# Five gather slots in three aggregation passes, an earlier gather in the last norm, and a slot table stored by partition

## The chip, the cores and the metric

The kernel runs on one core of a Trainium2 chip. The metric is the device time of one execution in microseconds (us), lower is better. The engines are named as in the profile: PE (TensorE, matmul), DVE (VectorE), ACT (ScalarE), POOL (GpSimd), SP (SyncE, which only issues DMAs here).

## The reference, cut to what matters

Four graph layers follow each other on 10,000 nodes of 512 features (fp32) with 5,000 edges sorted by destination, each in the form `x = x + layer(relu(layernorm(x)))`. What they share is a sum over the edges that end in a node.

```
h = jnp.maximum(_layernorm(x), 0.0); x = x + _L0_gnn_ref(h, edge_index, edge_attr, ...)  # edge and node MLPs
h = jnp.maximum(_layernorm(x), 0.0); x = x + _L1_gnn_ref(h, W, b, gamma, beta, edge_index)
...
def _L1_gnn_ref(...):
    for l in range(3):
        h = x @ W[l].T
        agg = segment_sum(h[src] * norm[:, None], dst, N) + b[l]      # src, dst with self loops
        x = relu(gamma[l] * (agg - mean) * rsqrt(var + eps) + beta[l]) # mean, var over all nodes
def _L2_gnn_ref(...):   # three layers: h = segment_sum((h @ W)[row] * norm, col) + b, relu between
def _L3_gnn_ref(...):   # concat(h, segment_sum(h[src], dst) / degree) @ W + b, relu
```

## The kernel before, in words

Nodes lie in 79 tiles of 128 (the last one partly filled), edges in 40 tiles of 125. The order of work on each engine is written out by hand, one Python function for each engine and stage (`agg_pool`, `agg_vector`, `agg_tensor` and so on), and semaphores tie the engines together.

**Edge sums.** Since the edges are sorted, each node tile has at most 128 incoming edges, one per slot. At the start the kernel counts for each edge its rank among those of its destination tile, and POOL scatters one 16-byte row per edge (source row, edge row, node within the tile) into `slots_dram`, a table of 80 x 128 rows in DRAM that was filled with "no edge" before (`setup_sync_late`, line 391: `slot_table<-empty`). It is read back into SBUF during the edge stage (`table_sync`). From then on a sum over edges of tile t is: POOL gathers up to 128 rows of the `table` in DRAM by an indirect DMA into a slot of the ring `rr` (`wide_gather`, through `take`, line 605), DVE builds a 128x128 selection matrix (`select`, line 1353), PE multiplies both (`summed`, line 1362, two passes for fp32, into `yps`), and DVE adds the result to the node's own row (`mix`, line 1369). Rows without an edge have an index beyond the table and are not fetched.

**Stages.** (0) the edge MLP; at its start SP issues all loads in one queue, line 391 among them, and behind it the weights `W2` (line 654, `w_raw<-in_L_gnn_W`), while POOL gathers the rows of edge group 1 (`edge_gather`) and DVE takes their statistics (line 729, `ln_st<-rows`). (1) the node MLP. (2) three aggregation passes A0, A1, A2 of the second layer, with dense stages D1 and D2 between them. In a pass PE does for each tile `summed`, then turns tile t-1 (line 620), ACT copies it back (line 1449) and scales the node's own row (line 1435), and DVE does `select`, `mix` and `bn_stats` (line 1460). In A0 the node's own rows are loaded from DRAM as well, five tiles ahead (`kept<-table`, line 1417). (3) the stages G1 to G3. (4) G4, the last norm with the sum of the third layer: `summed`, `mix`, layer norm statistics on DVE (lines 1061, 1065, 1069), the power -1/2 and the shift on POOL (`ln_pow` line 1073, `ln_shift` line 1077), the norm on ACT into `tb`, and a store of it. (5) the last layer, edges and nodes.

**The ring.** `rr` has three slots everywhere. Gather t waits until the sum of tile t-3 has read its slot. In G4 the gathers stand in POOL's program between the powers and shifts. DVE's order in G4 matters below: `mix` of tile t comes first, then the moments of tile t-1.

Of the kernel before, what the change touches and what calls it, by code (L numbers as in the profile page):

```python
# [12 lines left out]
P = 128  # L13
SLOTS = 128
EPS = 1e-5
FAR = 1 << 20
EXP_MAX = 20.0


def build(nc, a, out):  # L20
# [29 lines left out]
    with ExitStack() as ctx:  # L50
# [59 lines left out]
        def chunks(w):  # L110
            return w.rearrange("(c p) d -> p c d", p=P)
# [134 lines left out]
        z_area.close()  # L246
        kz_hi = sb("kz_hi", [P, 2, D], F32R)
        kz_lo = sb("kz_lo", [P, 2, D], F32R)
        rr = sb("rr", [P, 3, D])
        sel = sb("sel", [P, 2, P])  # L250
        tb = sb("tb", [P, 2, D])
        b_row = sb("b_row", [P, D])
        st_k = sb("st_k", [P, 2, 6])
        mv_k = sb("mv_k", [P, 2, 2])
# [22 lines left out]
            plan("E", name, total)  # L277
        plan_ring("E", "mput", ET, 2)
        for w_, n_ in (("W1", WC), ("W2", KC), ("W3b", KC), ("W3a", KC), ("W4", KC)):
            if w_ == "W1":  # L280
                plan(w_, "wide_wl", 32)
            else:
                plan(w_, "wl", 16)
            plan(w_, "whi", n_)
            plan(w_, "wlo", n_)
# [21 lines left out]
        plan_ring("N", "ntput", NT, 2)  # L307

        for p_ in ("A0", "A1", "A2"):
            plan_ring(p_, "kg", NT, 3)  # L310
            if p_ == "A0":
                plan_ring(p_, "kown", NT, 5)
            for name, total in (("ksel", NT), ("ks", NT), ("kscale", NT), ("kmix", NT), ("kt", NT), ("kev", NT),
                                ("kst", KC * (NQ + 1)), ("bn", KC + 6), ("bnp", 1), ("bnl", 48), ("zeroed", 1)):
                plan(p_, name, total)
# [71 lines left out]
        def setup_sync_late(sp):  # L387
            sp.dma_start(b1_col[:, :], column(a[L0 + "b1"]), allow_slow_non_contiguous=True).then_inc(s_bias, 16)
            sp.dma_start(b2_col[:, :], column(a[L0 + "b2"]), allow_slow_non_contiguous=True).then_inc(s_bias, 16)
            sp.wait_ge(s_memset, 8)  # L390
            sp.dma_start(slots_dram.rearrange("(a p) c -> p a c", p=P), empty[:, :, :]).then_inc(s_empty, 16)

        def setup_vector(dve):
            dve.wait_ge(s_const, 7)
# [71 lines left out]
        def positions_vector(dve):  # L466
            dve.wait_ge(s_rank, N_RANK)
            dve.tensor_scalar(over[:, :], rank[:, :], float(SLOTS), float(FAR), ALU.is_ge, ALU.mult).then_inc(s_pos, 1)
            dve.scalar_tensor_tensor(out=rank[:, :], in0=tile_f[:, :], scalar=float(P), in1=rank[:, :],
                                     op0=ALU.mult, op1=ALU.add).then_inc(s_pos, 1)  # L470
            dve.wait_ge(s_pos, 6)
            dve.tensor_tensor(position[:, :], rank[:, :], over[:, :], ALU.add).then_inc(s_pos, 1)
            dve.wait_ge(s_memset, 5)
            dve.tensor_scalar(src_a[:, :], src_col[:, :], float(GA), None, ALU.add).then_inc(s_pos, 1)
            dve.tensor_scalar(src_b[:, :], src_col[:, :], float(GB), None, ALU.add).then_inc(s_pos, 1)
            dve.tensor_copy(payload[:, :, 1], edge_row[:, :]).then_inc(s_pos, 1)
            dve.tensor_copy(payload[:, :, 2], node_i[:, :]).then_inc(s_pos, 1)
            dve.tensor_copy(payload[:, :, 3], node_i[:, :]).then_inc(s_pos, 1)
            dve.wait_ge(s_pos, 8)
            dve.tensor_copy(payload[:, :, 0], src_a[:, :]).then_inc(s_pos, 1)  # L480
            dve.tensor_scalar(deg1[:, :], degree[:, :], 1.0, None, ALU.add).then_inc(s_dinv, 1)
            dve.tensor_scalar(rdeg[:, :], degree[:, :], 1.0, None, ALU.max).then_inc(s_dinv, 1)
            dve.wait_ge(s_dinv, 2)
            dve.reciprocal(rdeg[:, :], rdeg[:, :]).then_inc(s_dinv, 1)
            dve.wait_ge(s_count, 1)
            dve.tensor_scalar(many[:, :], yps[0][:, 0:NTT], float(SLOTS), None, ALU.is_gt).then_inc(s_dinv, 1)
# [14 lines left out]

        def table_sync(sp):
            sp.wait_ge(s_put, 16 * ET)
            sp.dma_start(slots[:, :, :], slots_dram.rearrange("(a p) c -> p a c", p=P)).then_inc(s_slots, 16)

        def table_vector(dve):
            dve.wait_ge(s_inv, 1)
# [138 lines left out]
        def edge_sync(sp):  # L646
# [11 lines left out]
            for g in range(2, EG + 2):  # L658
# [8 lines left out]
                    table_sync(sp)  # L667
                if g == EG + 1:
                    sp.wait_ge(*at("Et", WC * EG - 1))
                    sp.dma_start(rows[:, 12:16, :], chunks(a[L0 + "W4"])).then_inc(S("W4wl"), 16)  # L670
                    sp.wait_ge(*at("W3awhi", KC))
                    sp.wait_ge(*at("W3awlo", KC))
                    sp.dma_start(w_raw[:, :, :], chunks(a[L1 + "W"][0])).then_inc(S("B0wl"), 16)
# [264 lines left out]
        def edge_scalar(act):  # L938
# [403 lines left out]
        def group(q):  # L1342
            return slice(4 * q, min(4 * q + 4, NT))

        def wide_gather(pool, p_, t, n, end, col):
            if t >= 3:
                pool.wait_ge(*at(p_ + ("kt" if p_ == "SE" else "ks"), t - 2))
            take(pool, rr[:, t % 3, :], table[0:end, :], col[:, t:t + 1]).then_inc(S(f"{p_}kg{t % 3}"), 16)

        def select(dve, p_, t):  # L1350
            if t >= 2:
# [3 lines left out]

        def summed(pe, p_, t, evicted):

            pe.wait_ge(*at_dma(p_ + "kg", t, 3))
            pe.wait_ge(*at(p_ + "ksel", t + 1))
            if t >= 2:  # L1360
                pe.wait_ge(*at(p_ + evicted, t - 1))
            pe.matmul(yps[t % 2][:, :], sel[:, t % 2, :], rr[:, t % 3, :], start=True, stop=True)\  # L1362
                .then_inc(S(p_ + "ks"), 1)

        def mix(dve, p_, t):
# [53 lines left out]
        def agg_pool(pool, l, is_crowded):  # L1419
            p_ = f"A{l}"  # L1420
            if l > 0:
                landed(pool, f"D{l}kput4", NT, 4)
            else:
                pool.memset(rr[:, :, :], 0.0).then_inc(S("A0zeroed"), 1)
                pool.wait_ge(*at("A0zeroed", 1))
            spill_pool(pool, 1 + l, GB, src_a, rr, is_crowded)
            for t in range(NT):
                wide_gather(pool, p_, t, NT, GB, slot_src)
            pool.wait_ge(*at(p_ + "bn", KC + 1))
            pool.tensor_tensor(bn_rs[:, :], bn_rs[:, :], minus_half[:, 0:KC], ALU.pow).then_inc(S(p_ + "bnp"), 1)  # L1430

# [267 lines left out]
        def gcn_pool(pool, p_, is_crowded):  # L1699
# [3 lines left out]
            spill_pool(pool, sp, end, spill_col, rr, is_crowded)  # L1703
            for t in range(-3, NT):
                if t + 3 < NT:
                    wide_gather(pool, p_, t + 3, NT, end, col)
                if p_ == "G3" and t >= 0:
                    if t == 0:
                        pool.wait_ge(*at("G3brow", 16))
# [63 lines left out]
        def last_norm_pool(pool, is_crowded):  # L1773
            landed(pool, "G3kput", NT, 2)
            spill_pool(pool, 6, GB, src_a, rr, is_crowded)
            for t in range(-2, NT):
                if t + 2 < NT:
                    wide_gather(pool, "G4", t + 2, NT, GB, slot_src)
                if t >= 0:
                    i = t % 2  # L1780
                    ln_pow(pool, "G4pow_k", "G4ln_k", t, rs_k[:, t:t + 1], mv_k[:, i, 1:2])
# [44 lines left out]
        def sage_edge_pool(pool):  # L1826
            landed(pool, "G4kput", NT, 2)
            for k in range(ET):
                wide_gather(pool, "SE", k, ET, GB + NR, src_b)

        def sage_edge_scalar(act):
            landed(act, "G4kput", NT, 2)
# [36 lines left out]
        def sage_node_pool(pool, is_crowded):  # L1869
            landed(pool, "SEkput", ET, 2)  # L1870
            spill_pool(pool, 7, GA, edge_row, rr, is_crowded)
            for t in range(NT):
                wide_gather(pool, "F", t, NT, GA, slot_edge)

        def sage_h(act, t):
            if t >= 2:
# [173 lines left out]
```

## Time and profile before

| | |
|---|---|
| median of 3 runs | 4255.72 us (4252.32 to 4256.78) |
| the profiled execution's own time | 4258.97 us |
| its span | 4257.3 us |
| PE busy | 88% |
| DVE, ACT, POOL busy | 64%, 47%, 35% |

The span is what the rows below are taken from. A row of the timeline gives start, length, engine, line, operation and, in brackets, how long the engine had been idle and what ended that. In a row of the windows the columns are: stretch and its length, busy time and number of instructions of PE, PE's weight load, DVE, ACT, POOL, then the granted TensorE clock (1 is full speed), the mean busy share of the DMA engines (it can pass 1 when two queues have packets open on one engine) and GB/s. For a gather the length is that of POOL's instruction; the data lands later.

### The profile page before, as it was taken

To read this page: it belongs to the slowest core of one execution; us is meant where nothing else is said; L and a number is where in the kernel's file an instruction comes from. 1 tells how busy PE (TensorE), PEld (TensorE's weight loads), DVE (VectorE), ACT (ScalarE), POOL (GpSimd) and SP (SyncE) were. 2 spreads that over 40 slices of the span, in tenths; PEclk is the share of its full clock that TensorE was granted. 3 is DMA by queue.
4 is the path that set the end of the run, shared out by engine and by line. 5 is a ranking of instruction groups with operands and counts; after the bars stand their busy time and mean duration, and the time that the engine had idled before them with its cause. 6 is when DMAs were issued, how large, how long until landed. Compare 5 with 4: busy or idle time off the path is not lost.

```text
span 4257.3 us, 50240 instructions
## 1 busy us (share of the span) xinstructions
PE 3749.3 (88%) x16481; PEld 2775.7 (65%) x16481; DVE 2728.3 (64%) x5366; ACT 1999.3 (47%) x3200; POOL 1507.9 (35%) x1787
## 2 busy tenths in 40 slices
PE   5899977999999977898799889999999964469999
PEld 4677765777777743785487468867767731137777
DVE  6655645999999957546744877755556643322776
ACT  3566664556556645445544667632222221123332
POOL 3342104656556534004300522222245544432222
PEclk8999988999999999999999999999999975569999
DMA  6133323222222255122122246633345532234222
GB/s 106 56 112 106 92 73 101 87 87 87 87 89 91 80 151 171 75 97 87 57 97 103 74 152 221 216 105 98 99 141 161 165 119 93 91 124 141 98 97 93
DMA packets 282997, 466.52 MB, mean 110 GB/s; under 512 B 84970, under 2 KB 84970, under 8 KB 282738
## 3 DMA queue, kind: packets, MB, share of 16 engines
q1 hardware_dynamic: 221298, 349.85, 25.0%
q0 software_dynamic: 61440, 113.43, 10.2%
q8 instruction: 137, 2.24, 0.2%
q14 instruction: 122, 1.00, 0.1%
HBM read 298.20 MB, written 248.79 MB: 128 GB/s over the span
## 4 chain that ended last, share of the span: by engine, by line
PE 72%; DMA 11%; issue 6%; DVE 5%; ACT 4%; POOL 2%; POOLq 0%; SPq 0%; DVEq 0%; ACTq 0%
PE acc L613 16%; PE acc L615 16%; PE acc L614 16%; DMA rr<-table,slot_src 9%; PE yps L1362 9%; PE tps L620 6%; PE acc L1310 2%; DMA w_raw<-in_L_gnn_W 1%; PE yps L620 1%; PE acc L620 1%; PE acc L790 1%; PE acc L792 1%; PE acc L791 1%; PE yps L829 1%; ACT e_buf L892 1%
## 5 line engine op out<-in xcount | busy, mean ns | idle before, releaser
L1362 PE MATMUL yps<-rr,sel 128*128 128x512 f32 x1106 | 679.6, 701 | 304.8 <-DMA rr<-table,slot_src 282.5
L613 PE MATMUL acc<-w_hi,kz_lo 128*128 128x512 f32 x2056 | 840.4, 409 | 29.7 <-DVE kz_lo L1379 27.8
L615 PE MATMUL acc<-w_hi,kz_hi 128*128 128x512 f32 x2056 | 809.1, 394 | 0.0
L614 PE MATMUL acc<-w_lo,kz_hi 128*128 128x512 f32 x2056 | 804.3, 391 | 0.0
L605 POOL DMA_INDIRECT rr<-table,slot_src x395 | 409.3, 1036 | 955.1 <-issue 558.1
L1369 DVE SCALAR_TENSOR_TENSOR kept<-yps,dinv,kept 128x512 f32<-128x512 f32 x474 | 355.6, 750 | 573.2 <-PE yps L1362 571.4
L1384 ACT ACTIVATE kz_hi<-tps 128x512 fp32r<-128x512 f32 x356 | 212.6, 598 | 847.4 <-PE tps L620 847.4
L1362 PEld LDWEIGHTS yps<-rr,sel 128*128 128x128 f32 x1106 | 203.5, 210 | 498.1 <-DMA rr<-table,slot_src 456.8
L613 PEld LDWEIGHTS acc<-w_hi,kz_lo 128*128 128x128 f32 x2056 | 389.4, 189 | 100.3 <-issue 27.4
L615 PEld LDWEIGHTS acc<-w_hi,kz_hi 128*128 128x128 f32 x2056 | 388.1, 189 | 87.0
L614 PEld LDWEIGHTS acc<-w_lo,kz_hi 128*128 128x128 f32 x2056 | 390.5, 190 | 72.3 <-issue 0.2
L620 PEld LDWEIGHTS tps<-ident,kept 128*128 128x128 f32 x1580 | 199.0, 142 | 212.0 <-issue 178.7
L1379 DVE TENSOR_TENSOR kz_lo<-tps,kz_hi 128x512 fp32r<-128x512 f32 x198 | 137.0, 692 | 263.9 <-ACT kz_hi L1384 263.9
L1073 POOL TENSOR_TENSOR ln_rs<-ln_mv,minus_half 128x1 f32<-128x1 f32 x237 | 131.5, 555 | 465.0 <-DVE ln_mv L1069 464.9
L1379 DVE TENSOR_TENSOR kz_lo<-kept,kz_hi 128x512 fp32r<-128x512 f32 x158 | 109.4, 692 | 226.5 <-ACT kz_hi L1384 226.5
L620 PE MATMUL tps<-ident,kept 128*128 128x128 f32 x1580 | 239.7, 275 | 1.2 <-DVE kept L1369 1.2
L1449 ACT ACTIVATE kept<-tps 128x512 f32<-128x512 f32 x237 | 141.5, 597 | 180.0 <-PE tps L620 178.4
L1073 POOL TENSOR_TENSOR rs_k<-mv_k,minus_half 128x1 f32<-128x1 f32 x158 | 87.6, 555 | 361.2 <-DVE mv_k L1069 359.3
L1384 ACT ACTIVATE kz_hi<-kept 128x512 fp32r<-128x512 f32 x158 | 99.8, 632 | 222.7 <-PE acc L615 222.7
L1353 DVE TENSOR_SCALAR sel<-iota_row,slot_node 128x128 f32<-128x128 f32 x553 | 198.3, 361 | 6.3 <-DMA table<-tb_buf 6.3
L1518 ACT ACTIVATE kept<-kept,bn_bias,bn_scale 128x512 f32<-128x512 f32 (+1 forms) x240 | 190.6, 799 | 24.9 <-DVE bn_bias L1499 24.9
L1791 ACT ACTIVATE tb<-kept,nb_k,rs_k 128x512 f32<-128x512 f32 x79 | 64.2, 813 | 268.6 <-POOL nb_k L1077 268.6
(242 smaller groups left out, 8269.9 us busy)
## 6 DMA issues: line engine op xcount, KB each, us to landing
table<-tb SPq DMA_DIRECT2D x356, 256.0 KB, 3.2
table<-kept SPq DMA_DIRECT2D x158, 256.0 KB, 2.0
x_d<-y_buf SPq DMA_DIRECT2D x79, 256.0 KB, 3.4
table<-tb_buf SPq DMA_DIRECT2D x79, 256.0 KB, 3.5
kept<-table SPq DMA_DIRECT2D x79, 256.0 KB, 3.9
rr<-x_d SPq DMA_DIRECT2D x79, 256.0 KB, 2.9
x_d<-kept SPq DMA_DIRECT2D x79, 256.0 KB, 3.2
x_in<-x_d SPq DMA_DIRECT2D x79, 256.0 KB, 2.9
```

Of the source, the lines that this page charges most:

```text
L605: return pool.indirect_dma_start(dest, None, table[:, :], bass.IndirectOffsetOnAxis(ap=col, axis=0), bounds_check=table.shape[0] - 1, oob_ ...
L613: pe.matmul(y, lo[:, cs], wh[:, w_at + c, :], start=open_ and c == 0, stop=False)
L614: pe.matmul(y, hi[:, cs], wl[:, w_at + c, :], start=False, stop=False)
L615: last = pe.matmul(y, hi[:, cs], wh[:, w_at + c, :], start=False, stop=close and c == KC - 1)
L620: last = pe.transpose(bank[:, c * P:(c + 1) * P], source[:, c * P:(c + 1) * P], ident[:, :])
L1073: pool.tensor_tensor(rs, var, minus_half[:, 0:1], ALU.pow).then_inc(S(key), 1)
L1353: dve.tensor_scalar(sel[:, t % 2, :], iota_row[:, :], slot_node[:, t:t + 1], None, ALU.is_equal)\
L1362: pe.matmul(yps[t % 2][:, :], sel[:, t % 2, :], rr[:, t % 3, :], start=True, stop=True)\
L1369: dve.scalar_tensor_tensor(out=kept[:, t, :], in0=yps[t % 2][:, :], scalar=dinv[:, t:t + 1], in1=kept[:, t, :], op0=ALU.mult, op1=ALU.add) ...
L1379: dve.tensor_tensor(lo, source, hi.bitcast(F32), ALU.subtract).then_inc(S(p_ + "kzlo"), 1)
L1384: nc.scalar.activation(kz_hi[:, t % 2, :], source, func).then_inc(S(p_ + "kzhi"), 1)
L1518: nc.scalar.activation(r, r, ACT.Relu, scale=bn_scale[:, c:c + 1], bias=bn_bias[:, c:c + 1])\
```

## The change

Three things, and what they need. (1) In A0, A1 and A2 the gathers go into `rr5` with five slots, laid over `rr` and `tb` (which moved next to each other; `tb` is not used in those passes), with five semaphores. Gather t now waits for the sum of tile t-5. (2) In G4 POOL issues gather t+3, not t+2, ahead of the power of tile t. (3) The slot table is stored with the rank as the slow index (row = rank x 80 + tile, before tile x 128 + rank), so that each partition's 80 rows of 16 bytes are one contiguous piece of 1280 bytes in the fill and in the read back. `FAR` doubles to keep unused rows out of the table, one wait on DVE orders the ranks' update, and the load of `W4` counts on another semaphore.

```diff
-FAR = 1 << 20
+FAR = 1 << 21
...
+        rows_area = ExitStack()
+        rr5 = sb("rr5", [P, 5, D], F32, rows_area)
+        rows_area.close()
         rr = sb("rr", [P, 3, D])
+        tb = sb("tb", [P, 2, D])
         sel = sb("sel", [P, 2, P])
-        tb = sb("tb", [P, 2, D])
...
         for p_ in ("A0", "A1", "A2"):
-            plan_ring(p_, "kg", NT, 3)
+            plan_ring(p_, "kg", NT, 5)
...
-            sp.dma_start(slots_dram.rearrange("(a p) c -> p a c", p=P), empty[:, :, :]).then_inc(s_empty, 16)
+            sp.dma_start(slots_dram.rearrange("(p a) c -> p a c", p=P), empty[:, :, :]).then_inc(s_empty, 16)
...
-            dve.scalar_tensor_tensor(out=rank[:, :], in0=tile_f[:, :], scalar=float(P), in1=rank[:, :],
+            dve.wait_ge(s_pos, 5)
+            dve.scalar_tensor_tensor(out=rank[:, :], in0=rank[:, :], scalar=float(NTT), in1=tile_f[:, :],
...
-            sp.dma_start(slots[:, :, :], slots_dram.rearrange("(a p) c -> p a c", p=P)).then_inc(s_slots, 16)
+            sp.dma_start(slots[:, :, :], slots_dram.rearrange("(p a) c -> p a c", p=P)).then_inc(s_slots, 16)
...
+        def agg_gather(pool, p_, t):
+            if t >= 5:
+                pool.wait_ge(*at(p_ + "ks", t - 4))
+            take(pool, rr5[:, t % 5, :], table[0:GB, :], slot_src[:, t:t + 1]).then_inc(S(f"{p_}kg{t % 5}"), 16)
...
-            pe.matmul(yps[t % 2][:, :], sel[:, t % 2, :], rr[:, t % 3, :], start=True, stop=True)\
+            pe.matmul(yps[t % 2][:, :], sel[:, t % 2, :], rr5[:, t % 5, :] if agg else rr[:, t % 3, :],
+                      start=True, stop=True)\
...
-                pool.memset(rr[:, :, :], 0.0).then_inc(S("A0zeroed"), 1)
+                pool.memset(rr5[:, :, :], 0.0).then_inc(S("A0zeroed"), 1)
...
-                wide_gather(pool, p_, t, NT, GB, slot_src)
+                agg_gather(pool, p_, t)
...
         def last_norm_pool(pool, is_crowded):
...
-            for t in range(-2, NT):
-                if t + 2 < NT:
-                    wide_gather(pool, "G4", t + 2, NT, GB, slot_src)
+            for t in range(-3, NT):
+                if t + 3 < NT:
+                    wide_gather(pool, "G4", t + 3, GB, slot_src)
```

POOL's program at the start of G4, before. `w2mm` is the semaphore that counts the sums, `lnst` the statistics, `lnpow` powers and shifts:

```order
1167 L605 DMA rr<-table,slot_src 128x512 x3
1168 L1073 TENSOR_TENSOR rs_k<-mv_k,minus_half 128x1 [waits lnst]
1169 L1077 TENSOR_SCALAR nb_k<-mv_k,rs_k 128x1 [waits lnpow]
1170 L605 DMA rr<-table,slot_src 128x512 [waits w2mm]
1171 L1073 TENSOR_TENSOR rs_k<-mv_k,minus_half 128x1 [waits lnst]
1172 L1077 TENSOR_SCALAR nb_k<-mv_k,rs_k 128x1 [waits lnpow]
```

The same place with the change:

```order
1167 L609 DMA rr<-table,slot_src 128x512 x3
1168 L609 DMA rr<-table,slot_src 128x512 [waits w2mm]
1169 L1077 TENSOR_TENSOR rs_k<-mv_k,minus_half 128x1 [waits lnst]
1170 L1081 TENSOR_SCALAR nb_k<-mv_k,rs_k 128x1 [waits lnpow]
1171 L609 DMA rr<-table,slot_src 128x512 [waits w2mm]
1172 L1077 TENSOR_TENSOR rs_k<-mv_k,minus_half 128x1 [waits lnst]
1173 L1081 TENSOR_SCALAR nb_k<-mv_k,rs_k 128x1 [waits lnpow]
```

One gather more stands ahead of the first power; everywhere else the three kinds alternate as before, with gathers one tile further ahead.

PE's program at the start of A0, before. `mg0` to `mg2` are the semaphores of the ring's slots, `v2` counts `mix`:

```order
5726 L1362 MATMUL yps<-rr,sel 128x512 [waits sel,mg0]
5727 L1362 MATMUL yps<-rr,sel 128x512 [waits sel,mg1]
...
5730 L1362 MATMUL yps<-rr,sel 128x512 [waits v2,sel,mg2]
...
5733 L1362 MATMUL yps<-rr,sel 128x512 [waits v2,sel,mg0]
...
5736 L1362 MATMUL yps<-rr,sel 128x512 [waits v2,sel,mg1]
```

And with the change, where five slots follow each other (the name's number is left out, so `rr5` reads `rr`):

```order
5726 L1372 MATMUL yps<-rr,sel 128x512 [waits sel,mg0]
5727 L1372 MATMUL yps<-rr,sel 128x512 [waits sel,mg1]
...
5730 L1372 MATMUL yps<-rr,sel 128x512 [waits v2,sel,mg2]
...
5733 L1372 MATMUL yps<-rr,sel 128x512 [waits v2,sel,mg3]
...
5736 L1372 MATMUL yps<-rr,sel 128x512 [waits v2,sel,mg4]
```

PE's order is the same; only the slot that each sum waits for differs.

## Rows read from the trace of the kernel before

**Rows 1.** Page, part 4: shares of the chain that ended last, by line

```profile
PE acc L613 16%; PE acc L615 16%; PE acc L614 16%; DMA rr<-table,slot_src 9%; PE yps L1362 9%; PE tps L620 6%; PE acc L1310 2%; DMA w_raw<-in_L_gnn_W 1%; PE yps L620 1%; PE acc L620 1%; PE acc L790 1%; PE acc L792 1%; PE acc L791 1%; PE yps L829 1%; ACT e_buf L892 1%
```

**Rows 2.** Windows: the passes A0, A1, A2, the stage G4, and a short stretch

```profile
1528.00:1707.00 179.00, 126.56 (x487) 66.52 (x488) 120.21 (x231) 96.63 (x161) 79.38 (x79) 0.95 0.62 179
1942.00:2092.00 150.00, 123.94 (x486) 65.89 (x486) 118.37 (x230) 95.93 (x160) 79.38 (x79) 0.96 0.28 76
2328.00:2474.00 146.00, 121.69 (x471) 63.58 (x471) 119.26 (x231) 96.11 (x161) 80.38 (x79) 0.97 0.28 78
3446.00:3777.00 331.00, 158.16 (x154) 38.89 (x154) 131.18 (x387) 63.96 (x80) 148.39 (x231) 0.53 0.29 94
...
8.00:16.00 8.00, 0.00 (x0) 0.00 (x0) 2.85 (x7) 0.06 (x1) 4.99 (x5) 1.00 1.05 325
```

**Rows 3.** The chain in order of time: first sums of A0, A1, G4, last sum of G4

```profile
1534.65 2.09 PE yps L1362 x2
...
1947.00 3.78 PE yps L1362 x4
...
3451.25 3.80 PE yps L1362 x4
...
3777.05 4.11 PE yps L1362 x4
```

**Rows 4.** Timeline of pass A1, rows of POOL

```profile
2053.20 1.00 POOL L605 DMA_INDIRECT rr<-table,slot_src  x1 [1.13 <-PE yps L1362]
...
2058.29 1.01 POOL L605 DMA_INDIRECT rr<-table,slot_src  x1 [1.02 <-PE yps L1362]
...
2067.53 0.99 POOL L605 DMA_INDIRECT rr<-table,slot_src  x1 [0.31 <-issue]
2068.83 1.00 POOL L605 DMA_INDIRECT rr<-table,slot_src  x1 [0.30 <-issue]
```

**Rows 5.** The same timeline, rows of DVE and PE

```profile
2059.20 0.75 DVE L1369 SCALAR_TENSOR_TENSOR kept<-yps,dinv,kept 128x512 f32<-128x512 f32 x1
...
2060.65 0.75 DVE L1369 SCALAR_TENSOR_TENSOR kept<-yps,dinv,kept 128x512 f32<-128x512 f32 x1
...
2061.61 1.12 PE L1362 MATMUL yps<-rr,sel 128*128 128x512 f32 x2 [0.57 <-DMA rr<-table,slot_src]
```

**Rows 6.** Timeline of G4: one round of its loop

```profile
3600.85 2.08 PE L1362 MATMUL yps<-rr,sel 128*128 128x512 f32 x2 [0.70 <-DMA rr<-table,slot_src]
...
3602.97 0.75 DVE L1369 SCALAR_TENSOR_TENSOR kept<-yps,dinv,kept 128x512 f32<-128x512 f32 x1 [1.11 <-PE yps L1362]
...
3604.13 0.56 POOL L1073 TENSOR_TENSOR rs_k<-mv_k,minus_half 128x1 f32<-128x1 f32 x1 [0.32 <-DVE mv_k L1069]
...
3605.50 1.09 POOL L605 DMA_INDIRECT rr<-table,slot_src  x1 [0.45 <-issue]
...
3609.36 2.08 PE L1362 MATMUL yps<-rr,sel 128*128 128x512 f32 x2 [0.68 <-DMA rr<-table,slot_src]
```

**Rows 7.** Timeline of G4's start, POOL: two gathers with power and shift between

```profile
3457.61 1.13 POOL L605 DMA_INDIRECT rr<-table,slot_src  x1 [0.46 <-issue]
...
3460.18 1.09 POOL L605 DMA_INDIRECT rr<-table,slot_src  x1 [0.46 <-issue]
```

**Rows 8.** Timeline of the kernel's start

```profile
24.52 26.37 SPq L654 DMA_DIRECT2D w_raw<-in_L_gnn_W  x1
...
46.11 0.69 DVE L729 BATCH_NORM_STATS2 ln_st<-rows 128x6 f32<-128x512 f32 x1 [15.70 <-DMA rows<-in_x,src_g]
...
58.29 2.19 ACT L929 ACTIVATE wc_hi<-w_raw 128x512 fp32r<-128x512 f32 x4 [6.97 <-DMA w_raw<-in_L_gnn_W]
```

**Rows 9.** DMA issues: count, KB each, us to landing

```profile
slot_table<-empty SPq DMA_DIRECT2D x1, 160.0 KB, 30.5
slots<-slot_table SPq DMA_DIRECT2D x1, 160.0 KB, 14.7
```

**Rows 10.** Timeline of the start of A0, POOL

```profile
1526.43 1.38 POOL L1424 MEMSET rr<- 128x1536 f32 x1 [12.30 <-DMA table<-tb_buf]
```

More of the change, by code:

```diff
@@ L279, in build @@
         for w_, n_ in (("W1", WC), ("W2", KC), ("W3b", KC), ("W3a", KC), ("W4", KC)):
-            if w_ == "W1":
-                plan(w_, "wide_wl", 32)
+            if w_ in ("W1", "W4"):
+                plan(w_, "wide_wl", 32 if w_ == "W1" else 16)
             else:
@@ L669, in edge_sync @@
                     sp.wait_ge(*at("Et", WC * EG - 1))
-                    sp.dma_start(rows[:, 12:16, :], chunks(a[L0 + "W4"])).then_inc(S("W4wl"), 16)
+                    sp.dma_start(rows[:, 12:16, :], chunks(a[L0 + "W4"])).then_inc(S("W4wide_wl"), 16)
                     sp.wait_ge(*at("W3awhi", KC))
@@ L980, in edge_scalar @@
                         edge_z_scalar(act, g + 1, j - 2)
-            act.wait_ge(*at("W4wl", 16))
+            act.wait_ge(*at("W4wide_wl", 16))
             for c in range(KC):
@@ L1343, in group, with wide_gather @@
             return slice(4 * q, min(4 * q + 4, NT))
-        def wide_gather(pool, p_, t, n, end, col):
+        def wide_gather(pool, p_, t, end, col):
             if t >= 3:
@@ L1356, in summed @@
         def summed(pe, p_, t, evicted):
-            pe.wait_ge(*at_dma(p_ + "kg", t, 3))
+            agg = p_ in ("A0", "A1", "A2")
+            pe.wait_ge(*at_dma(p_ + "kg", t, 5 if agg else 3))
             pe.wait_ge(*at(p_ + "ksel", t + 1))
@@ L1705, in gcn_pool @@
                 if t + 3 < NT:
-                    wide_gather(pool, p_, t + 3, NT, end, col)
+                    wide_gather(pool, p_, t + 3, end, col)
                 if p_ == "G3" and t >= 0:
@@ L1828, in sage_edge_pool @@
             for k in range(ET):
-                wide_gather(pool, "SE", k, ET, GB + NR, src_b)
+                wide_gather(pool, "SE", k, GB + NR, src_b)
         def sage_edge_scalar(act):
@@ L1872, in sage_node_pool @@
             for t in range(NT):
-                wide_gather(pool, "F", t, NT, GA, slot_edge)
+                wide_gather(pool, "F", t, GA, slot_edge)
         def sage_h(act, t):
```

## The prediction

> **What bounds the kernel now.** I read the chain that ended last first, since it says on which stages time can be won. Three quarters of it are matmuls of the dense stages, which this change leaves alone, but 9% (some 400 us) is waiting for a gather into `rr` [rows 1]. The windows by stage then say where. In the three passes PE is busy 126.56 of 179.00, 123.94 of 150.00 and 121.69 of 146.00 us; DVE is at 67 to 82%, POOL at about half, the DMA engines at 0.62 in A0 and 0.28 in A1 and A2. In G4 every engine is below half, DMA stands at 0.29 and the granted clock is 0.53, the lower of its two levels for nearly the whole stage [rows 2]. So no engine and no queue is full in these stages: they wait for latency. The timeline says which loop. In A1 a sum waits 0.57 us for its gather [rows 5], while the gather's issue waits 1.02 to 1.13 us for a sum [rows 4]: each waits for the other, the sign of a ring that is too short. Three gathers later the same place comes round, 2053.20 to 2058.29, so 5.09 us for 3 tiles, 1.70 us a tile [rows 4].
>
> **Term 1, the passes.** With five slots the same loop of about 5.1 us serves five tiles, 1.02 us each, so it no longer binds. What is late next? DVE: where no gather was late, two `mix` start 2059.20 and 2060.65, 1.45 us apart, with `bn_stats` and `select` filling the time between [rows 5]. POOL: with nothing to wait for, gathers start 2067.53 and 2068.83, 1.30 us apart [rows 4]. DVE's 1.45 is the floor; I take 1.50 for the small misses that are left.
>
> A1: 150.00 us, of which 5.0 are before its first sum (1947.00) [rows 2, 3]. The other 145 us are 1.84 a tile over 79 tiles, 0.14 above the steady 1.70, or 11 us of irregular places (weights of the next layer turned and split, late issues of POOL). Weights stay, late issues should vanish under the deeper ring: I keep half, 5.5. After: 5.0 + 79 x 1.50 + 5.5 = 129. Saved 21. A2: 146.00, with the same fill 141, 1.785 a tile, so 6.7 irregular, 3.5 kept: 5.0 + 118.5 + 3.5 = 127. Saved 19. The ends of the range for both: no better than 1.65 a tile (saved 9 and 7), or 1.45 with nothing irregular (30 and 26).
>
> A0 also loads its own rows, 179 GB/s in all at share 0.62 [rows 2]. Per tile that is 179 x 2.27 us = 406 KB. At 1.50 us it would need 270 GB/s; the stretch at 8 to 16 us moved 325 [rows 2], so it fits, but nearer to full than elsewhere, and a gather will land later. I take 1.58. Its first sum comes 6.7 us after the window's start [rows 3]: 6.7 + 79 x 1.58 + 5 = 136.5, saved 42. Ends: 1.48 and 2 irregular (saved 53); 1.85 and 5 (saved 21). Clearing five slots instead of three takes 1.38 x 5/3 = 2.30 us [rows 10], and the first gather waits for it: 0.9 us lost. Term for A0: 41.
>
> **Term 2, G4.** One round goes: sum starts 3600.85; `mix` 3602.97; only behind it, in DVE's order, come the moments of the tile before, so its power starts 3604.13 and its shift behind; then the gather two tiles on, 3605.50; its sum starts 3609.36 [rows 6]. 8.51 us for two tiles, 4.26 a tile. With the change the gather behind that shift is the one three tiles on. The chain is the same, link by link, and the same length, but carries three tiles: 8.51 / 3 = 2.84 us. The new gather stands between the same shift and power as the old one, so no power gets later; its wait for its slot's sum is always over, since that sum came before the `mix` on which the shift hangs.
>
> What is late next is POOL itself: with gather, power and shift back to back it needs 3457.61 to 3460.18, 2.57 us a tile [rows 7]. Between 2.84 and 2.57 the clock decides. The sum takes 2.08 us at the lower level and 1.12 at the upper [rows 5, 6]. Now PE stands idle for most of half the stage (158.16 busy of 331.00, clock 0.53); at 2.84 us a tile it would be 73% busy at the lower level, about what A0 shows (71%), where the clock is 0.95 [rows 2]. So I expect it to rise. Then the chain is 8.51 - 0.96 = 7.55, or 2.52 a tile, and POOL's 2.57 binds. I take 2.65, nearer to POOL's floor. From first sum to last start is 3451.25 to about 3779.1 (two sums stand in the last row, 2.05 each), 327.9 us for 78 steps [rows 3]; after, 78 x 2.65 = 206.7. Saved 121; 106 if the clock stays low, 127 at the floor. The store of a tile through `tb` takes part only if it needs over 5.1 us for two tiles, and nothing there comes near (share 0.29 [rows 2]).
>
> **Term 3, the start.** The fill of the slot table is 160 KB in 10,240 pieces of 16 bytes and lands 30.5 us after issue [rows 9], some 5 GB/s. Behind it on SP's queue stands `W2`, whose issue alone takes 26.37 us. Beside it POOL's gathers of group 1 crawl: DVE is idle 15.70 us for the first, until 46.11. Then ACT is idle 6.97 us for `W2`, until 58.29 [rows 8]. With 128 pieces of 1280 bytes both waits should go. DVE has the work that sets this stretch, so I count its 15.7, and of ACT's wait only 1.3, since DVE had work of its own meanwhile: 17. Ends: 10 (PE has queued work that covers the first part) and 22.7 (both waits in full). What comes after the stretch is a chain of the same links and starts that much earlier. The read back (14.7 us [rows 9]) lies in the middle of the edge stage and its reader comes much later: nothing. The scatter's rows go to other addresses, the same number of 16-byte writes; they too are read much later: nothing. The added DVE wait is part of that hidden work.
>
> **Sum.** 17 + 41 + 21 + 19 + 121 = 219. 4257.3 - 219 = 4038 us of span. The profiled execution's own time lies 1.7 us above its span, and 3.3 above the median of the three runs; the forecast is 4039 us. A measurement of this kernel tells about 0.2%, 8.5 us, from no change.
>
> **A rule weighed against the trace.** In pass A1 POOL's gather instruction takes 1.00 us beside a DVE that is busy four fifths of the time, in G4 1.09 [rows 2, 4, 6]. The Trainium skill, in SBUF — State Buffer, "SBUF: two separate sides", says that GpSimd, which writes the descriptors of its own DMAs, is locked out while VectorE runs an operation in a mode that takes the port they share. It gives 3.1 us for a DMA of 0.62 us under such an operation; by that figure the passes would need some 3.4 us a tile (an estimate from that page) and lose over 300 us. By the row, at 1.00 us, they gain. The change packs gathers and DVE work closer than any stretch of this trace, which is why it stays a rival.
>
> **Rivals.** (a) *As above*: the passes at DVE's pace, G4 at POOL's, the start free. 4039 us. With all terms at their good ends it is 4001, with all at their bad ends 4107; since they hardly fall together, its own range is 4007 to 4075. Chance 0.73. (b) *The passes stay bound by the gathers.* If gathers in flight share something that serves one after another, five in flight only land later. For it: in A0, where share is 0.62, tiles take longer than in A1. Against it: A1 has the DMA engines at 0.28 and gathers 1.3 us apart [rows 2, 4]. Then only G4 and the start gain: 4257 - 121 - 17 = 4119. Chance 0.11. (c) *The clock stays low in G4 and A0 is held by its own loads*: 4257 - 17 - 20 - 21 - 19 - 106 = 4074. For it: G4 has been at the lower level throughout. Chance 0.09. (d) *The change in G4 does nothing*, because three gathers in flight there find another gate (store, slot, POOL): 4.2 us a tile stay, 4257 - 98 = 4159. Against it: the first three gathers of the stage are already issued together. Chance 0.05. (e) *Slower: each gather instruction stretches.* POOL writes for each gather in the time of the instruction; if DVE's work holds it up by e us, the passes go at 1.30 + e and G4 at 2.57 + e. With 79 tiles and now 2.18, 1.84, 1.785 and 4.2 us, the gain 79 x (10.0 - 6.47 - 4e) + 17 is gone at e = 0.94, a gather of 1.94 us instead of 1.00. At e = 1.05 it is 4257 + 36 = 4293. Against it: the gathers of these groups take 0.99 to 1.13 us [rows 4, 6, 7]. Chance 0.02.
>
> **How the numbers follow.** The likeliest is (a), 4039 us. From 4007 to 4110 the range holds nearly all of (a) and (c) and the mild half of (b). Faster by over 0.2% in all but (e) and a combination of (b) and (d): 0.97. Within: 0.01. Slower: 0.02.
>
> **What would show it.** In the profile after: windows of A0, A1, A2 of about 136, 129 and 127 us, DVE there above 90% and the waits of POOL for a sum nearly gone; `mix` every 1.45 to 1.50 us. G4 of about 210 us with gathers 2.57 to 2.84 apart, and a granted clock above 0.9 or, if (c), still 0.5. The fill landing in under 5 us, `ln_st` with no wait of 15 us, `W2` landing some 6 us after its issue. It is wrong if sums still wait for gathers in A1 while POOL does not wait (b), if a gather's instruction has grown (e), or if a queue that I took as idle, SP's in A0 above all, ends the waits.

## The result: 0.950 of the time before

The changed kernel took 4045.43 us (median of 4 runs, 4040.65 to 4046.62) against 4256.25 for the kernel before (4252.32 to 4261.99, 4 runs): ratio 0.9503, 95% interval 0.9492 to 0.9515. The forecast was 4039 us, so the total missed by 6 us. The single terms missed by more, in both directions: G4 gave 17 us less than forecast and the three passes 12 us more, so the nearness of the total is partly luck. One step was wrong: TensorE's clock in G4 did not rise. And the irregular places of the passes were priced too high.

The first gather of each stage marks where the time went (starts read from the timelines of both kernels, us; "length" is to the first gather of the next stage, with the dense stage between them):

| stage | before: start | length | after: start | length | difference | forecast |
|---|---|---|---|---|---|---|
| ahead of A0 | | 1528.79 | | 1512.04 | -16.8 | -17 and +0.9 |
| A0, D1 | 1528.79 | 414.0 | 1512.04 | 365.8 | -48.2 | -42 |
| A1, D2 | 1942.83 | 385.7 | 1877.83 | 361.0 | -24.7 | -21 |
| A2, G1 | 2328.56 | 454.7 | 2238.82 | 434.8 | -19.9 | -19 |
| G2 | 2783.25 | 332.1 | 2673.57 | 331.8 | -0.3 | 0 |
| G3 | 3115.32 | 331.4 | 3005.37 | 331.5 | +0.1 | 0 |
| G4 | 3446.71 | 341.4 | 3336.90 | 237.4 | -104.0 | -121 |
| SE, F to the end | 3788.15 | 469.2 | 3574.33 | 470.2 | +1.0 | 0 |

### The profile page after: what moved, and what is told of

It reads as the page before. It is cut to its first block, busy times and chain, and to the rows that moved or that the text cites. A ratio compares the mean times of both kernels' runs of the same rounds, so it can differ in the third digit from the quotient of the medians.

```text
span 4044.5 us, 50240 instructions
## 1 busy us (share of the span) xinstructions
PE 3721.0 (92%) x16481; PEld 2769.3 (68%) x16481; DVE 2709.5 (67%) x5366; ACT 2001.1 (49%) x3200; POOL 1508.8 (37%) x1787
## 2 busy tenths in 40 slices
DMA packets 262774, 466.52 MB, mean 115 GB/s; under 512 B 64491, under 2 KB 64747, under 8 KB 262515
## 3 DMA queue, kind: packets, MB, share of 16 engines
q0 software_dynamic: 61440, 113.43, 10.3%
## 4 chain that ended last, share of the span: by engine, by line
PE 76%; DVE 7%; issue 5%; ACT 4%; DMA 4%; POOL 2%; POOLq 0%; DVEq 0%; ACTq 0%; SPq 0%
PE acc L617 17%; PE acc L619 17%; PE acc L618 17%; PE yps L1372 9%; PE tps L624 7%; DMA rr<-table,slot_src 3%; PE acc L1314 2%; DVE st_all L1471 1%; DVE kept L1380 1%; POOL rr L609 1%; PE yps L624 1%; PE acc L624 1%; ACT rows L755 1%; PE acc L794 1%; PE acc L796 1%
## 5 line engine op out<-in xcount | busy, mean ns | idle before, releaser
L1372 PE MATMUL yps<-rr,sel 128*128 128x512 f32 x1106 | 668.3, 691 | 131.5 <-DMA rr<-table,slot_src 110.4
L1446 ACT ACTIVATE kept<-kept,dinv 128x512 f32<-128x512 f32 x237 | 168.3, 713 | 27.9 <-DMA table<-kept 16.0
```

Of the source, the lines that this page charges most:

```text
L1372: pe.matmul(yps[t % 2][:, :], sel[:, t % 2, :], rr5[:, t % 5, :] if agg else rr[:, t % 3, :], start=True, stop=True)\
```

## The profile after

First the page: the chain that ended last (part 4, shares by engine, then by line), and from part 5 the sums' group (xcount, busy us, mean ns, idle us before them and what ended most of it).

```profile
span 4044.5 us, 50240 instructions
...
PE 76%; DVE 7%; issue 5%; ACT 4%; DMA 4%; POOL 2%; POOLq 0%; DVEq 0%; ACTq 0%; SPq 0%
PE acc L617 17%; PE acc L619 17%; PE acc L618 17%; PE yps L1372 9%; PE tps L624 7%; DMA rr<-table,slot_src 3%; PE acc L1314 2%; DVE st_all L1471 1%; DVE kept L1380 1%; POOL rr L609 1%; PE yps L624 1%; PE acc L624 1%; ACT rows L755 1%; PE acc L794 1%; PE acc L796 1%
...
L1372 PE MATMUL yps<-rr,sel 128*128 128x512 f32 x1106 | 668.3, 691 | 131.5 <-DMA rr<-table,slot_src 110.4
```

Waiting for a gather into `rr` fell from 9% of the chain to 3% [rows 1]. In its place DVE's `st_all` and `kept` appear, the two large operations of its round in the passes. Windows of the three passes, of G4, and of a stretch of A1 in which nothing is irregular (columns as in [rows 2]):

```profile
1511.00:1650.00 139.00, 118.66 (x490) 65.51 (x490) 121.51 (x253) 97.75 (x162) 79.32 (x81) 0.94 0.71 230
1878.00:2004.00 126.00, 116.73 (x490) 65.29 (x490) 114.31 (x233) 96.22 (x161) 78.92 (x79) 0.97 0.32 87
2239.00:2363.00 124.00, 116.61 (x473) 64.42 (x474) 113.02 (x231) 95.64 (x160) 79.82 (x79) 0.95 0.33 89
3337.00:3566.00 229.00, 158.32 (x157) 39.30 (x158) 131.75 (x389) 63.95 (x80) 148.45 (x231) 0.52 0.41 136
1920.00:1975.00 55.00, 54.54 (x229) 30.24 (x228) 55.00 (x115) 45.63 (x77) 36.91 (x37) 1.00 0.32 88
```

The counts are those of before; the same work stands in less time. In the stretch of 55 us DVE has no idle time at all. PE shows 54.54, but its matmuls overlap in these records, so that says less (two experiments below compare the two engines). The GB/s in A0 went from 179 to 230, the DMA share from 0.62 to 0.71 [rows 2]. What PE waited for gathers in A0, before (1528 to 1707) and after (1511 to 1650), as total, times and longest:

```profile
PE yps L1362 <- DMA rr<-table,slot_src: 51.6, 53, 11.2
...
PE yps L1372 <- DMA rr<-table,slot_src: 14.3, 5, 11.8
```

The longest of each, 11.2 and 11.8 us, comes from the idle time ahead of the pass; without it, 40 us became 2.5. In G4 the granted clock is 0.52: for nearly the whole stage still the lower of the two levels, 1.2 GHz.

A round of A1, DVE and POOL, to read beside [rows 4, 5]:

```profile
1929.52 0.75 DVE L1380 SCALAR_TENSOR_TENSOR kept<-yps,dinv,kept 128x512 f32<-128x512 f32 x1
...
1930.18 0.69 DVE L1471 BATCH_NORM_STATS2 st_all<-kept 128x6 f32<-128x512 f32 x1
1930.27 1.00 POOL L609 DMA_INDIRECT rr<-table,slot_src  x1 [0.45 <-issue]
...
1930.78 0.27 DVE L1362 TENSOR_SCALAR sel<-iota_row,slot_node 128x128 f32<-128x128 f32 x1
...
1930.96 0.75 DVE L1380 SCALAR_TENSOR_TENSOR kept<-yps,dinv,kept 128x512 f32<-128x512 f32 x1
```

Two `mix` start 1.44 us apart, with no bracket: DVE waits for nothing. And G4, the answer to [rows 6]:

```profile
3452.56 2.07 PE L1372 MATMUL yps<-rr,sel 128*128 128x512 f32 x2 [0.45 <-DMA rr<-table,slot_src]
...
3454.67 0.75 DVE L1380 SCALAR_TENSOR_TENSOR kept<-yps,dinv,kept 128x512 f32<-128x512 f32 x1 [0.85 <-PE yps L1372]
...
3455.55 2.08 PE L1372 MATMUL yps<-rr,sel 128*128 128x512 f32 x2 [0.93 <-DMA rr<-table,slot_src]
...
3455.91 0.55 POOL L1077 TENSOR_TENSOR rs_k<-mv_k,minus_half 128x1 f32<-128x1 f32 x1
...
3457.28 1.09 POOL L609 DMA_INDIRECT rr<-table,slot_src  x1 [0.45 <-issue]
...
3458.42 2.08 PE L1372 MATMUL yps<-rr,sel 128*128 128x512 f32 x2 [0.80 <-DMA rr<-table,slot_src]
...
3461.04 2.07 PE L1372 MATMUL yps<-rr,sel 128*128 128x512 f32 x2 [0.54 <-DMA rr<-table,slot_src]
```

The sum that follows from the gather at 3457.28 is the last of this piece. So the round is sum 3452.56, `mix` 3454.67, power 3455.91, gather 3457.28, sum 3461.04: 8.48 us, where it was 8.51, and it now carries three tiles, 2.83 us each. All of G4 (sums from 3342.29 to 3565.24, 78 steps) goes at 2.86.

The start, in rows to set beside [rows 8 to 10] (DMA issues, then the timeline):

```profile
slot_table<-empty SPq DMA_DIRECT2D x1, 160.0 KB, 1.9
slots<-slot_table SPq DMA_DIRECT2D x1, 160.0 KB, 10.3
```

```profile
24.24 0.43 SPq L658 DMA_DIRECT2D w_raw<-in_L_gnn_W  x1
...
30.63 0.69 DVE L733 BATCH_NORM_STATS2 ln_st<-rows 128x6 f32<-128x512 f32 x1 [0.44 <-DMA rows<-in_x,src_g]
...
40.86 2.18 ACT L933 ACTIVATE wc_hi<-w_raw 128x512 fp32r<-128x512 f32 x4
...
1508.83 2.23 POOL L1435 MEMSET rr<- 128x2560 f32 x1 [12.30 <-DMA table<-tb_buf]
```

The fill lands in 1.9 us, `W2` is issued in 0.43 us instead of 26.37, DVE's wait of 15.70 us is 0.44, and ACT's of 6.97 is gone: its row of `wc_hi` starts 17.4 us earlier than before [rows 8]. The memset grew by 0.85 us.

## Experiments

The first three each do one part of the change alone.

**Ring only.** The kernel before with five slots in A0, A1 and A2:

```diff
-            plan_ring(p_, "kg", NT, 3)
+            plan_ring(p_, "kg", NT, 5)
...
-                wide_gather(pool, p_, t, NT, GB, slot_src)
+                agg_gather(pool, p_, t)
```

> Five gather slots in the three passes, with the last norm's gather and the slot table as before. My account: the passes go from latency bound to DVE/PE bound, 1.5 to 1.58 us a tile. After minus before, read stage by stage, the passes gave about 48 + 25 + 20 = 93 us, so 4256 - 93 = 4163 us, ratio 0.978. Rival (the passes' gain is only there because the earlier start or the table's layout made the gathers land sooner): well under 93 us, above 4200 us.

Measured: 4170.45 us, ratio 0.9794 (0.9775 to 0.9812), span 4164.0, so 93 us less than the 4257.3 before.

**G4 only.** The kernel before with G4's gathers three tiles ahead and so ahead of the power:

```diff
-            for t in range(-2, NT):
-                if t + 2 < NT:
-                    wide_gather(pool, "G4", t + 2, NT, GB, slot_src)
+            for t in range(-3, NT):
+                if t + 3 < NT:
+                    wide_gather(pool, "G4", t + 3, NT, GB, slot_src)
```

> Only the last norm's gather goes one tile further ahead; three slots in the passes, old table. My account: the loop of 8.5 us carries three tiles instead of two, 103 us less: 4153 us, ratio 0.976. Rival (most of the gain in that stage needs the other parts): above 4190 us.

Measured: 4147.95 us, ratio 0.9738 (0.9716 to 0.976), span 4145.6, so 112 us less. Its G4 is 234.6 us long (3441.21 to 3675.84), 107 less than before; A0 and A1 with their dense stages, which this edit does not touch, are 3 and 4 us shorter too, so a stage's length is good to a few us only.

**Table only.** The kernel before with the slot table laid by partition:

```diff
-            sp.dma_start(slots_dram.rearrange("(a p) c -> p a c", p=P), empty[:, :, :]).then_inc(s_empty, 16)
+            sp.dma_start(slots_dram.rearrange("(p a) c -> p a c", p=P), empty[:, :, :]).then_inc(s_empty, 16)
```

> Only the slot table lies by partition. My account: the fill no longer blocks the queues at the start, 16 to 17 us less: 4239 us, ratio 0.996; fill landing in about 2 us. Rival (the scatter at new addresses costs something, or the stall at the start only moves to a later wait): less than 8 us of gain.

Measured: 4243.96 us, ratio 0.9964 (0.9951 to 0.9976), span 4240.2, so 17 us less. The three parts give 93 + 112 + 17 = 222; together they gave 213. By the medians, each against the kernel before in the same session (4259.19), they give 89 + 111 + 15 = 215, and together 211. They add up to within the few us just named.

**A ring of four.** The changed kernel with four slots in the passes:

```diff
-            plan_ring(p_, "kg", NT, 5)
+            plan_ring(p_, "kg", NT, 4)
```

> The changed kernel with four slots instead of five in the three passes. If the ring's loop of about 5.1 us is what binds, four slots give 1.28 us a tile in A1 and A2, below the 1.45 of the engines, so those two passes lose nothing or a few us; A0, whose gathers land later, is 6.7/4 = 1.68 against 1.58 and loses up to 8 us. 4045 to 4058 us. Rival (each slot more helps in proportion, since landing times scatter): half of the 93 us is lost, 4090 us.

Measured: 4061.53 us, ratio 0.9536 (0.9517 to 0.9555), span 4059.0. A1 and its dense stage took 364.3 us, 3 more than with five slots, but A0 and its own took 379.8, 14 more. In A0, beside the loads of its own rows, a gather takes longer to land (median 4.6 us in this run against 3.3 in A1), and there the fifth slot counts. I had put it at 8 us or less, and the median lies above the 4045 to 4058 expected.

**More work on DVE in the passes.** The changed kernel with one more compare, 128 x 80, for each tile of A0, A1 and A2, whose result nothing reads:

```diff
+                    dve.tensor_scalar((nb_k if t % 2 else rs_k)[:, :], iota_row[:, 0:NTT], slot_node[:, t:t + 1], None,
+                                      ALU.is_equal).then_inc(S(p_ + "dup"), 1)
```

> The changed kernel with one more DVE instruction per tile in A0, A1 and A2 (a compare of 128x80 into an unused buffer, about 0.17 to 0.2 us from start to start). If DVE's 1.45 us is what binds, as the prediction put it, the whole of it shows: 237 x 0.17 to 0.2 = 40 to 48 us, 4085 to 4093 us. If DVE has slack and PE's round binds: under 15 us.

Measured: 4074.1 us, ratio 0.9556 (0.954 to 0.9572), span 4070.8, 26 more than the changed kernel. It lies between the two expectations. DVE's rows of A1:

```profile
1939.73 0.74 DVE L1380 SCALAR_TENSOR_TENSOR kept<-yps,dinv,kept 128x512 f32<-128x512 f32 x1
...
1940.99 0.27 DVE L1362 TENSOR_SCALAR sel<-iota_row,slot_node 128x128 f32<-128x128 f32 x1
1941.17 0.25 DVE L1488 TENSOR_SCALAR nb_k<-iota_row,slot_node 128x80 f32<-128x80 f32 x1
1941.34 0.74 DVE L1380 SCALAR_TENSOR_TENSOR kept<-yps,dinv,kept 128x512 f32<-128x512 f32 x1
```

The compare takes 0.25 us, but its row overlaps the next one's, and it adds 0.17 us to the round, as expected: 1.61 instead of 1.44. Over 79 tiles that is 13.4 us a pass, 40 in all. The three passes' gathers took 6.2, 10.6 and 8.8 us more (A0, A1, A2). So four fifths of it go onto the end in A1, two thirds in A2 and under half in A0. The rest went into time in which DVE had been idle: between the first and the last sum of A1 its busy time grew by 12.6 us and its idle time fell by 2. So DVE is the bound of A1 and A2 for most of their rounds, not for all. The expectation erred by counting the price in every round. What held DVE in A0, gathers or loads, no run separates.

**More work on PE in the passes.** The changed kernel with two more turns of a block for each tile (74 of 79), into a bank that nothing reads, and two waits that keep this bank free:

```diff
+                if t < 19 or t >= 24:
+                    for r in range(2):
+                        pe.transpose(acc[0][:, 0:P], ident[:, :], ident[:, :])
```

> Two more turns of a 128x128 block on PE for each tile of A0, A1 and A2 (skipped for tiles 19 to 23), some 0.12 us each at the upper clock by the four turns that take 0.60 us. They write a bank that nobody reads. Theory one (PE's own round of sum and turns is as long as DVE's 1.45 us, so both bound the passes): each pass grows by 0.24 x 74 = 18 us, A0 somewhat less, 40 to 55 us in all, median 4085 to 4100. Theory two (DVE alone bounds them and PE waits inside its round): the turns fall into PE's gaps, under 15 us in all, median below 4060.

Measured: 4061.25 us, ratio 0.9518 (0.9501 to 0.9535), span 4058.3, 14 more; the median is just above the 4060 of the second theory. The passes' gathers took 2.2, 6.7 and 5.2 us more, for about 18 us of turns in each. A1's rows of PE:

```profile
1932.03 0.38 PE L1522 MATMUL acc<-ident 128*128 128x128 f32 x2
...
1932.24 1.02 PE L1372 MATMUL yps<-rr,sel 128*128 128x512 f32 x2
...
1933.11 0.60 PE L624 MATMUL tps<-ident,kept 128*128 128x128 f32 x4
...
1933.54 0.38 PE L1522 MATMUL acc<-ident 128*128 128x128 f32 x2
```

The round is 1.51 us and PE has no idle time in it. The added turns take 0.21 us of it (1932.03 to 1932.24), so PE's own round is some 1.30 us. Against DVE's 1.45 that is 0.15 us of slack: the other engine that looks full in the window is not the bound, but it is close behind.

**PE kept busy in G4.** The changed kernel with eight turns behind each tile's sum, into a bank that nothing reads. It adds work to the engine that G4 waits for, to test the step on the clock:

```diff
+            pe.wait_ge(*at("G3kow", NT))
...
+                for r in range(8):
+                    pe.transpose(acc[0][:, 0:P], ident[:, :], ident[:, :])
```

> The changed kernel with eight extra 128x128 transposes into an unused PSUM bank behind each sum of G4 (their result is read by nobody). It tests the step that failed: the clock. PE's share of busy time rises above 90%; if the clock then goes to its upper level, the sum takes 1.12 instead of 2.08 us and the stage goes at POOL's 2.57 us a tile, 4020 to 4025 us. If the clock stays low, the transposes cost 1.7 us a tile on PE and the stage gets slower: above 4090 us.

Measured: 4029.42 us, ratio 0.9449 (0.9433 to 0.9465), below the changed kernel with its 0.9503 (0.9492 to 0.9515). The windows of G4 between 3400 and 3500 us, first of the changed kernel, then of this one, and two sums of this one:

```profile
3400.00:3500.00 100.00, 71.41 (x70) 17.39 (x70) 58.42 (x175) 27.85 (x35) 66.22 (x105) 0.52 0.42 138
```

```profile
3400.00:3500.00 100.00, 77.17 (x380) 47.77 (x380) 62.97 (x189) 31.62 (x39) 73.39 (x115) 0.98 0.47 152
...
3441.23 1.12 PE L1372 MATMUL yps<-rr,sel 128*128 128x512 f32 x2 [0.67 <-DMA rr<-table,slot_src]
...
3443.78 1.12 PE L1372 MATMUL yps<-rr,sel 128*128 128x512 f32 x2 [0.55 <-DMA rr<-table,slot_src]
```

The clock is 0.98, a sum takes 1.12 us instead of 2.08, and sums start 2.55 us apart. With 310 matmuls more per 100 us the stage is shorter: 223.0 us against 237.4, which is 14 of the 19 us by which the span fell (4025.9). Two things differ from what was expected: PE's busy share is 77%, not over 90%, and the gathers come 2.71 us apart on average, not at POOL's 2.57. The median is 4 us above the expected 4020 to 4025, in a session in which the kernel before took 10 us more (4266.48).

**Five slots in G4.** The changed kernel with a ring of five in G4 too, over `kz_lo` and `rr` (`rr7` begins with the two buffers of `kz_hi`, which this ring leaves out), gathers five tiles ahead:

```diff
+            take(pool, rr7[:, 2 + t % 5, :], table[0:GB, :], slot_src[:, t:t + 1]).then_inc(S(f"G4kg{t % 5}"), 16)
...
-            for t in range(-3, NT):
-                if t + 3 < NT:
-                    wide_gather(pool, "G4", t + 3, GB, slot_src)
+            for t in range(-5, NT):
+                if t + 5 < NT:
+                    last_gather(pool, t + 5)
```

> The changed kernel, and in G4 too five slots (laid over buffers that are free there), gathers five tiles ahead. My account: with three slots the loop of 8.5 us gives 2.84 to 2.95 us a tile; with five it gives 1.7, and POOL's own work (gather, power, shift: 2.57) is the next bound: about 20 us less, 4025 us, gathers 2.57 apart, and less waiting of sums for gathers. If POOL is already the bound at three slots: no change, 4045.

Measured: 4018.1 us, ratio 0.942 (0.9404 to 0.9435), some 7 us below what was expected; G4 is 207.5 us long. POOL's rows of G4, and the chain's shares between 3400 and 3500 us:

```profile
3440.15 1.09 POOL L612 DMA_INDIRECT rr<-table,slot_src  x1 [0.45 <-issue]
3441.28 0.58 POOL L1080 TENSOR_TENSOR rs_k<-mv_k,minus_half 128x1 f32<-128x1 f32 x1
3441.95 0.27 POOL L1084 TENSOR_SCALAR nb_k<-mv_k,rs_k 128x1 f32<-128x1 f32 x1
3442.67 1.08 POOL L612 DMA_INDIRECT rr<-table,slot_src  x1 [0.45 <-issue]
...
by line: POOL rr L612 40.2%; POOL rs_k L1080 21.5%; issue 20.6%; POOL nb_k L1084 10.1%; DMA rr<-table,slot_src 4.7%; PE yps L1380 2.1%; POOLq L612 1.1%
```

With five slots G4 reaches POOL's floor, 2.52 us a tile here (2.57 in [rows 7]), with the clock at only 0.60 in that stretch: with gathers far enough ahead, a sum of 2.08 us is hidden.

**And the shift on DVE.** The kernel just shown, with the tiny product `nb_k` computed by DVE, one tile later in its order, instead of by POOL:

```diff
-                    ln_shift(pool, "G4pow_k", t, nb_k[:, t:t + 1], mv_k[:, i, 0:1], rs_k[:, t:t + 1])
+            dve.scalar_tensor_tensor(out=nb_k[:, t:t + 1], in0=mv_k[:, t % 2, 0:1], scalar=-1.0,
+                                     in1=rs_k[:, t:t + 1], op0=ALU.mult, op1=ALU.mult).then_inc(S("G4shf"), 1)
```

> As the run before, and the shift of the last norm (265 ns and its gaps) goes from POOL to DVE, one tile late. If POOL is the bound of G4 at five slots, its tile becomes about 1.9 us and PE (2.09 at the lower clock) or DVE (about 2.0) is next: 2.1 to 2.2 us a tile, a further 30 us: 3990 to 4000 us. If something else binds (landing, the store through tb): 4025 us.

Measured: 3993.16 us, ratio 0.936 (0.9345 to 0.9376). Now the store is late. The chain's shares between 3400 and 3500 us, and the waits there (total, times, longest):

```profile
by line: DMA table<-tb 79.8%; ACT tb L1815 18.9%; issue 1.9%; ACTq L1814 0.4%
...
PEld yps L1380 <- DMA rr<-table,slot_src: 73.1, 48, 2.6
ACT tb L1815 <- DMA table<-tb: 62.0, 44, 2.7
```

ACT waits 62 us of 100 for a slot of `tb`, and the chain of that stretch is 79.8% that store. The time fell into the 3990 to 4000 us forecast for PE or DVE as the next bound, but the bound is the store, for which 4025 was expected: the number was luck. The gathers ran ahead of ACT: they come 1.87 us apart on average (3342.51 to 3488.62), ACT's norms 2.09 (3354.9 to 3518.0), and G4 is 179.3 us long.

**Four slots for the store.** On top of it, G4's stores go out of four slots, `tb` and the now idle `kz_hi`:

```diff
-                sp.dma_start(rows_of(table, t, GB), tb[:, t % 2, :]).then_inc(S(f"G4kput{t % 2}"), 16)
+                sp.dma_start(rows_of(table, t, GB), last_out(t)).then_inc(S(f"G4kput4{t % 4}"), 16)
```

> The version before this one (five slots in the last norm's pass, its shift on DVE) had a span of 3991.9 us; its gathers came 1.83 us apart in short runs and 2.2 us apart on average, because ACT waited 62 us of every 100 for the store of a tile out of the two slots of tb. Here the stores of that pass go out of four slots. Theory one (the slots of the store were the bound): POOL's gather and power, 1.85 us a tile, are late next; the pass is (2.2 - 1.85) x 79 = 28 us shorter and the median is 3960 to 3972 us. Theory two (the stores or the gathers share the queues' time, share 0.57 there): more stores in flight only land later, 3985 to 3995 us.

Measured: 3972.01 us, ratio 0.9307 (0.9289 to 0.9325), the fastest of all kernels here. The chain's shares between 3360 and 3460 us, and POOL's rows:

```profile
by line: POOL rr L612 40.9%; POOL rs_k L1080 28.2%; issue 24.7%; DMA rr<-table,slot_src 5.3%; PE yps L1380 1.1%; POOLq L612 0.4%
...
3430.12 1.04 POOL L612 DMA_INDIRECT rr<-table,slot_src  x1 [0.17 <-issue]
...
3431.20 0.58 POOL L1080 TENSOR_TENSOR rs_k<-mv_k,minus_half 128x1 f32<-128x1 f32 x1
...
3431.95 1.05 POOL L612 DMA_INDIRECT rr<-table,slot_src  x1 [0.18 <-issue]
```

POOL is the bound again, 1.83 us a tile and 1.91 on average (3340.86 to 3489.87 for 78 steps). G4 is 163.0 us long, where it was 341.4. The median lies at the slow end of what the first theory said, 3960 to 3972. That theory had the bound right and a figure wrong: the 2.2 us a tile that it gave to the gathers of the version before is the pace of ACT's norms and their stores in that stretch; the gathers came every 1.87 us. What got shorter is the end of the stage, from its last gather to the first of the next stage: 33.2 us there, 14.0 here. So the stage gave 16 us and not 28.

## Why the prediction was right, and where not

**What bounds the kernel now: right.** The passes and G4 were held by the latency of gathers. With more slots and nothing else, the kernel got 93 us shorter (ring only), with gathers one tile further ahead, G4 gave 107 (G4 only). One reading was off: the rows of the dense stages (`acc`) are a little over half of the chain, not three quarters [rows 1]; nothing in the sum uses it.

**Term 1, the passes: the mechanism right, the size 12 us too small** (81 forecast, 93 measured). DVE's round of 1.45 us is what came late next in A1 and A2; four fifths and two thirds of one more compare a round land on the end there, and most of one more piece of work on PE does not. From the first sum to the last, 78 steps, A0 took 122.4 us (1517.7 to 1640.1), A1 118.9 and A2 118.0, so 1.57, 1.52 and 1.51 us a step, with everything irregular in them. I had taken 1.58 and 1.50 and then added 5, 5.5 and 3.5 us of irregular places on top. In A0 nothing of these 5 us was left to add, in A1 and A2 some 1.9 and 1.0 us of the 5.5 and 3.5: this is the term that was mis-sized. The misses of A1 and A2 alone (4 and 1 us) are no larger than what an untouched stage varied by above; A0's 6 us are. Two gaps of about 4 us between gathers are left in A1 (1916.15 to 1920.01, 1972.24 to 1976.33) and one in A2, against 1.45 in the regular stretches. Through the second one of A1 PE's sums go on every 1.4 us; at the first PE itself stood idle for 2.33 us, and what held it is not shown.

**A0 beside its own loads: right.** The median gather in A0 (1530 to 1640) lands after 4.7 us, where it was 4.5, at a DMA share of 0.71 over the pass; the room was there. PE's wait for gathers ended nearly altogether. With four slots A0 is 14 us longer, so this needs the fifth.

**Term 2, G4: the failed step is "So I expect it to rise".** The granted clock stayed at 0.52. The chain itself was right link by link (8.48 us for three tiles, forecast 8.51), and with the clock low it had to bind, at 2.86 us a tile: 104 us saved instead of 121. The forecast for that case was 106. With the clock up, as in the run with PE kept busy, sums come 2.55 us apart in its regular stretch and the whole stage's gathers 2.71 on average (3334.73 to 3546.24), to either side of the 2.65 that I took; that stage is 118 us shorter than before, where I had 121. What was wrong was the comparison: 73% busy in G4 against 71% in A0, where the clock is 0.95. The two shares are not the same thing, because a matmul at the lower level is counted as busy for nearly twice as long (2.08 us a sum, 1.12 at the upper [rows 5, 6]). In equal units G4 has one sum of 1.12 us per 2.86 us, a share of 0.39, beside A0's 0.71. That shows why the comparison could not carry the step; the run with PE kept busy shows that more work in PE's gaps brings the clock up and what this is worth.

**POOL's floor in G4: right, but not reached.** It was hidden behind the chain's 2.86 us a tile. The run with five slots stands on it, at 2.52 us.

**Term 3, the start: right**, 17 us forecast and 17 measured by the table alone. The 0.9 us for the memset was 0.85. The read back still takes 10.3 us (14.7 before), but not for its pieces. The page of the profile counts 84,970 packets under 512 bytes before and 64,491 after, 20,479 fewer, which is the 10,240 of the fill and as many of the read back. Of the 10.3 us its issue on SP alone takes 6.36:

```profile
415.51 6.36 SPq L508 DMA_DIRECT2D slots<-slot_table  x1
```

Before it was 6.35. It is hidden either way, as the prediction had it, since the table alone gave what the start's two waits give.

**The rivals.** (b) that more gathers in flight only land later: not seen, 3.2 us before and 3.3 after in A1. (c) half came: the clock stayed low, but A0 was not held by its loads. That case had no line of its own; by the forecast's terms it is 4257 - 17 - 41 - 21 - 19 - 106 = 4053 us. (d) did not come. (e) the gather's instruction did not stretch: 1.00 us in A1 beside a DVE without any idle time, 1.08 to 1.09 in G4. Of the lock that the Trainium skill describes in SBUF — State Buffer, "SBUF: two separate sides", nothing is to be seen in these durations; the page ties it to the modes and operand kinds that take the shared port, and these rows do not show whether DVE's operations here are of such a kind.

The total came out nearer than its terms, by luck: 17 us too much in G4 and 12 too little in the passes. The last line of the sum slipped too: 4257.3 - 219, plus 1.7 and less 3.3, is 4037 us, not 4039, so by its own terms the forecast missed by 9 us.

## What to carry to other kernels

When a loop waits for latency on both sides (the consumer for the transfer, the issuer for a slot), its length divided by the slots is the time a tile, and the next bound is read from a stretch where nothing was late: here 1.45 us on DVE in A1 and 2.57 us on POOL in G4, and each came out to within 0.05 us once the ring was deep enough. Take such a rate either as a mean with its misses or as a floor plus misses, and don't mix the two. Before two busy shares of PE are compared, bring them to the same clock.

## What the runs showed that I had not expected

- **More matmuls made a stage faster.** In the rows of G4 above, PE stood idle for 0.45 to 0.93 us ahead of each sum, and the clock was at 1.2 GHz for nearly all of the stage (0.52). With eight turns of 128 x 128 a tile in those gaps it was at 2.4 GHz (0.98 in the same stretch), and the stage was 14 us shorter.
- **A fill in 16-byte pieces cost its neighbours.** Nobody waits for the fill, yet its layout alone was worth 17 us. The 10,240 pieces took 30.5 us [rows 9], and the weight load behind them on the same queue 26.37 us to issue [rows 8]; as 128 pieces of 1280 bytes, 1.9 us and 0.43 us.
- **Work added to the bounding engine did not show in full.** The compare added 0.17 us to a regular round, 40 us over the three passes, and 26 us reached the end.
- **G4 had more to give.** Five slots, the shift on DVE and four store slots in G4 took 71 us more off the span (4044.5 to 3973.5), each by what was late next: POOL at 2.52, the store, and POOL again at 1.83.
